# Expert stage of a hybrid conv/attention/expert kernel: query bias as one bf16 matmul of three parts, ScalarE's first differences moved ahead of the turned row, four maxima moved ahead of the picks

**Profile.** How to read it: one execution, slowest core, us unless ns; L and a number is a source line. 1 busy time by engine, 2 the same in 40 slices (tenths; PEclk the granted TensorE clock), 3 DMA queues, 4 the chain that set the end, 5 groups by cost and what they waited for, 6 DMA issues and landing times.

```text
span 4876.5 us, 70133 instructions
## 1 busy us (share of the span) xinstructions
PE 4270.8 (88%) x22978; PEld 2584.4 (53%) x22984; DVE 3571.9 (73%) x7669; ACT 2699.9 (55%) x3597; POOL 801.6 (16%) x389
## 2 busy tenths in 40 slices
PE   7999999999999999999979967789856777777783
PEld 3555555555555555555548844445424555555563
DVE  6888888888888888888652340434375999999997
ACT  3777777777777777777511122233312655655564
POOL 1222222222222222222210000000010221222122
PEclk9999999999999999999989987999977877877776
DMA  1000000000000000000300000000100000000000
GB/s 44 3 2 2 2 3 2 3 2 3 2 3 2 3 2 3 2 3 2 114 0 1 1 9 0 24 14 14 54 0 20 5 2 4 4 2 4 4 4 5
DMA packets 39953, 45.68 MB, mean 9 GB/s; under 512 B 20152, under 2 KB 29371, under 8 KB 38591
## 3 DMA queue, kind: packets, MB, share of 16 engines
q1 hardware_dynamic: 39152, 43.90, 2.9%
q10 hardware_dynamic: 720, 0.68, 0.0%
HBM read 35.76 MB, written 8.80 MB: 9 GB/s over the span
## 4 chain that ended last, share of the span: by engine, by line
PE 66%; issue 23%; DVE 4%; POOL 3%; ACT 3%; DMA 1%; DVEq 0%; ACTq 0%; SPq 0%; POOLq 0%
PE psum L1696 13%; PE psum L1707 10%; PE psum L1698 10%; PE psum L1697 10%; PE psum L1876 4%; PE psum L1682 3%; POOL late L710 3%; PE psum L1797 2%; PE psum L1796 2%; PE psum L1798 2%; PE psum L1909 2%; PE psum L1853 1%; PE psum L1790 1%; PE psum L1923 1%; PE psum L1939 1%
## 5 line engine op out<-in xcount | busy, mean ns | idle before, releaser
L1186 DVE SCALAR_TENSOR_TENSOR h_parts<-psum,h_parts 128x1024 fp32r<-128x1024 f32 x1024 | 1206.2, 1220 | 338.7 <-ACT h_parts L786 338.7
L786 ACT ACTIVATE h_parts<-psum 128x1024 fp32r<-128x1024 f32 x1024 | 995.0, 1024 | 550.7 <-PE psum L1682 550.6
L1696 PE MATMUL psum<-h_parts,w_parts 128*128 128x512 f32 x2044 | 899.3, 440 | 2.5 <-DVE h_parts L1186 2.5
L1698 PE MATMUL psum<-h_parts,w_parts 128*128 128x512 f32 x2044 | 808.8, 396 | 0.0
L1697 PE MATMUL psum<-h_parts,w_parts 128*128 128x512 f32 x2044 | 800.3, 392 | 0.0
L665 POOL TENSOR_TENSOR arena<-arena 128x1024 bf16<-128x1024 bf16 x256 | 489.2, 1911 | 1831.9 <-PE psum L1682 1180.2
L1193 DVE TENSOR_SCALAR arena<-psum,vec 128x512 f32<-128x512 f32 x1024 | 740.6, 750 | 0.4
L1696 PEld LDWEIGHTS psum<-h_parts,w_parts 128*128 128x128 f32 x2044 | 381.8, 187 | 612.2 <-issue 450.8
L792 ACT ACTIVATE arena<-psum,vec 128x512 f32<-128x512 f32 x1024 | 699.4, 691 | 5.9 <-PE psum L1698 2.7
L1707 PE MATMUL psum<-arena 128*32 128x512 f32 x4096 | 545.5, 605 | 0.9 <-ACT arena L792 0.9
L1698 PEld LDWEIGHTS psum<-h_parts,w_parts 128*128 128x128 f32 x2044 | 383.4, 188 | 89.9
(11 more groups left out here) (294 smaller groups left out, 5577.9 us busy)
## 6 DMA issues: line engine op xcount, KB each, us to landing
arena<-feature_parts SPq DMA_DIRECT2D x512, 2.2 KB
arena<-in_mlp_w SPq DMA_DIRECT2D x2, 4096.0 KB, 13.1
arena<-in_qkv_a SPq DMA_DIRECT2D x8, 768.0 KB, 4.2
arena<-in_x SPq DMA_DIRECT2D x4, 1024.0 KB, 9.9
position_bias<-arena SPq DMA_DIRECT2D x256, 16.0 KB
arena<-position_bias SPq DMA_DIRECT2D x8, 512.0 KB, 4.2
arena<-in_f_q_w SPq DMA_DIRECT2D x1, 4096.0 KB
out_x<-arena SPq DMA_DIRECT2D x16, 256.0 KB, 2.3
```

What stands on the lines that cost most here:

```text
L786: nc.scalar.activation(h1[:, g % 2, 0, two, :], ps[:, two, :], ACT.Relu).then_inc(s_hi_done, 1)
L1186: nc.vector.scalar_tensor_tensor(h1[:, g % 2, 1, two, :], ps[:, two, :], 0.0, h1[:, g % 2, 0, two, :].bitcast(F32), ALU.max, ALU.subtract) ...
L1696: mm(z, w1p[:, 0, :], hi, start=True, stop=False)
L1698: mm(z, w1p[:, 1, :], hi, start=False, stop=True).then_inc(s_z2_done, 1)
```

**Starting point.**

- median of 3 runs: 4878.61 us (4874.37 to 4890.3)
- the profiled execution: 4878.3 us, span 4876.5 us
- granted TensorE clock, mean over the span: 0.913 of full speed
- busy share of the span: TensorE 88%, weight loads 53%, VectorE 73%, ScalarE 55%, GpSimd 16%
- expert stage, 4200 to 4400 us: TensorE 158.34, VectorE 186.23, ScalarE 117.24, GpSimd 42.87 us busy; clock 0.78

**Task.**

```python
def _l2norm(x):
    n = jnp.sqrt(jnp.sum(x * x, axis=-1, keepdims=True))
    return x / jnp.maximum(n, 1e-12)
# b, s, d = 1, 2048, 512; H, QD, K, PK = 8, 256, 16, 256; HALF = 128
q = (hidden_states @ Wq.T + bq).reshape(b, s, H, QD)
mu = jnp.mean(q, axis=-1, keepdims=True)
var = jnp.mean((q - mu) ** 2, axis=-1, keepdims=True)
q = (q - mu) / jnp.sqrt(var + 1e-05) * ln_g + ln_b
q0, q1 = (q[..., :HALF], q[..., HALF:])
s0 = jnp.einsum('bshq,eq->bshe', _l2norm(q0), _l2norm(keys0))
s1 = jnp.einsum('bshq,eq->bshe', _l2norm(q1), _l2norm(keys1))
sc0, ix0 = jax.lax.top_k(s0, K)
sc1, ix1 = jax.lax.top_k(s1, K)
cs = (sc0[..., :, None] + sc1[..., None, :]).reshape(b, s, H, K * K)
ci = (ix0[..., :, None] + ix1[..., None, :]).reshape(b, s, H, K * K)
fs, pos = jax.lax.top_k(cs, K)
fi = jnp.take_along_axis(ci, pos, axis=-1)
w = jax.nn.softmax(fs, axis=-1)
down = expert_down[fi]
up = expert_up[fi]
inner = jnp.einsum('bsd,bshkd->bshk', hidden_states, down)
act = jax.nn.gelu(inner, approximate=False)
out = jnp.einsum('bshk,bshko->bso', act * w, up)
```

**Patch.** The query bias is split into three bf16 parts that sum to it: VectorE makes them before the attention, they go to a DRAM tensor, and come back as the first three rows of `BQ`, whose other rows are zero. The bias matmul of each bank then has a bf16 matrix of ones and the bf16 parts. ScalarE computes the absolute differences of its first one-hot group (16 instructions) before it copies the turned row, not after. VectorE takes four of the 16 first maxima before it waits for the turned picks, behind a wait for the first half of the scores and a small copy.

```diff
--- before.py
+++ after.py
@@ -78,6 +78,7 @@
 ACT_GROUPS = P // TG - DVE_GROUPS
 SUM_BANKS = (4, 6, 7, 4)
 PE_TAPS = 20
+AHEAD = 4
 
 
 
@@ -314,7 +315,10 @@
         IOTA2 = at(43392, 128, BF16).rearrange("p (e w) -> p e w", w=2)
         YO = at(43520, 512).rearrange("p (c t) -> p c t", c=CC)
         KT = at(7392, 512).rearrange("p (a e) -> p a e", a=2)
-        BQ = at(0, 2048)
+        BQ = at(0, 1024, BF16)
+        ONES16 = at(8032, P // 2, BF16)
+        QBR = [at(43904 + a, C * 4 // P) for a in (0, 16)]
+        QBP = at(43936, 24, BF16).rearrange("p (r j) -> p r j", r=3)
         LG = at(2048, 2)
         LB = at(2304, 2)
         VI = at(2560, 512).rearrange("p (h v k) -> p h v k", h=HEADS, v=2)
@@ -340,6 +344,7 @@
 
         FD = dram("feature_parts", [6, IMG, P, SIDE], BF16)
         WD = dram("first_layer_parts", [3, 3, P], BF16)
+        BQD = dram("query_bias_parts", [3, 4 * C], BF16)
         TD = dram("gate_logits", [BATCH, PIX])
         TD2 = dram("gate", [BATCH, PIX])
         BD = dram("position_bias", [IMG * P, PIX])
@@ -592,6 +597,7 @@
             sp.wait_ge(s_x2_done, 16 + 1)
 
             sp.dma_start(TW1, A["T_w1"].rearrange("(k p) o -> p k o", p=P)).then_inc(s_c_in, 16)
+            sp.dma_start(QBR[0], A["f_q_b"].rearrange("(p j) -> p j", p=P)).then_inc(s_w0_stored, 16)
             by_tile = lambda d: d.rearrange("b (t p) -> p (b t)", p=P)
             sp.wait_ge(s_tl_done, NBLK + 1)
             sp.dma_start(by_tile(TD), TL, allow_slow_non_contiguous=True).then_inc(s_td_stored, 16)
@@ -611,14 +617,17 @@
 
             sp.wait_ge(s_tl_mm, NBLK + 1)
             sp.dma_start(WOA, A["a_out_w"].rearrange("(k p) o -> p k o", p=P)).then_inc(s_woa_in, 16)
+            sp.wait_ge(s_idb_ready, 2)
+            sp.dma_start(BQD.rearrange("r (p j) -> p r j", p=P), QBP).then_inc(s_f_stored, 16)
             sp.wait_ge(s_pr_mm, 3 * UNITS)
             sp.dma_start(WQ, A["f_q_w"].rearrange("(k p) o -> p k o", p=P)).then_inc(s_d_in, 16)
             sp.dma_start(LOG, A["ln_out_g"].partition_broadcast(P)).then_inc(s_woa_in, 16)
             sp.dma_start(LOB, A["ln_out_b"].partition_broadcast(P)).then_inc(s_woa_in, 16)
 
             sp.wait_ge(s_xo_done, TILES + 1)
-            sp.wait_ge(s_bq_zero, 2)
-            sp.dma_start(BQ[0:1, :], A["f_q_b"].partition_broadcast(1)).then_inc(s_d_in, 16)
+            sp.wait_ge(s_bq_zero, 3)
+            sp.wait_ge(s_f_stored, 112)
+            sp.dma_start(BQ[0:3, :], BQD).then_inc(s_d_in, 16)
             for dst, name in ((LG, "f_ln_g"), (LB, "f_ln_b")):
                 sp.dma_start(dst, A[name].rearrange("(a p) -> p a", p=P), allow_slow_non_contiguous=True).then_inc(s_d_in, 16)
             sp.dma_start(KRAW, A["keys"]).then_inc(s_d_in, 16)
@@ -700,6 +709,7 @@
             pool.wait_ge(s_xo_done, TILES + 1)
             nc.gpsimd.memset(BQ, 0.0).then_inc(s_bq_zero, 1)
             nc.gpsimd.memset(ONES, 1.0).then_inc(s_bq_zero, 1)
+            nc.gpsimd.memset(ONES16, 1.0).then_inc(s_bq_zero, 1)
 
             def differences(i):
 
@@ -1030,18 +1040,20 @@
                 act.wait_ge(s_wt_mm, i + 1)
                 nc.scalar.copy(PICKA, ps[:, 5, 0:P]).then_inc(s_picka, 1)
 
+            def distances(i):
+
+                act.wait_ge(s_picka, i + 1)
+                for t in range(TG):
+                    a = TG * DVE_GROUPS + t
+                    ins = nc.scalar.activation(OHA[0][:, t, :], IOTA, ACT.Abs, scale=-1.0, bias=PICKA[:, a:a + 1])
+                ins.then_inc(s_abs_done, 1)
+
             def one_hot(i):
 
-                act.wait_ge(s_picka, i + 1)
                 for g in range(ACT_GROUPS):
-                    if g == 0:
-                        for t in range(TG):
-                            a = TG * DVE_GROUPS + t
-                            ins = nc.scalar.activation(OHA[g][:, t, :], IOTA, ACT.Abs, scale=-1.0, bias=PICKA[:, a:a + 1])
-                    else:
+                    if g:
                         act.wait_ge(s_apart_done, i * (ACT_GROUPS - 1) + g)
-                        ins = nc.scalar.activation(OHA[g], OHA[g], ACT.Abs)
-                    ins.then_inc(s_abs_done, 1)
+                        nc.scalar.activation(OHA[g], OHA[g], ACT.Abs).then_inc(s_abs_done, 1)
                     act.wait_ge(s_abs_done, i * ACT_GROUPS + (g + 1))
                     nc.scalar.activation(OHA[g], OHA[g], ACT.Relu, scale=-1.0, bias=v("one")).then_inc(s_oha_done, 1)
 
@@ -1057,6 +1069,7 @@
                     normalise_row(i + 1)
                 if not first:
                     stage_row(i - 1)
+                    distances(i - 1)
                 if not last:
                     act.wait_ge(s_in_mm, i + 1)
                     hidden(i + 1)
@@ -1087,6 +1100,7 @@
                 turn(i)
             turn(TILES - 1, last=True)
             stage_row(TILES - 1)
+            distances(TILES - 1)
             one_hot(TILES - 1)
             write_out(TILES - 1)
 
@@ -1318,6 +1332,12 @@
             nc.vector.tensor_scalar(TRE[0:BATCH, :], TRE[0:BATCH, :], sc[0:BATCH, 66:67], None, ALU.mult).then_inc(s_trp_done, 1)
 
             nc.vector.tensor_copy(IDB, ident[:, :]).then_inc(s_idb_ready, 1)
+            dve.wait_ge(s_w0_stored, 64)
+            step(nc.vector.tensor_copy(QBP[:, 0], QBR[0]))
+            step(nc.vector.tensor_tensor(QBR[1], QBR[0], QBP[:, 0], ALU.subtract))
+            step(nc.vector.tensor_copy(QBP[:, 1], QBR[1]))
+            step(nc.vector.tensor_tensor(QBR[0], QBR[1], QBP[:, 1], ALU.subtract))
+            nc.vector.tensor_copy(QBP[:, 2], QBR[0]).then_inc(s_idb_ready, 1)
 
             def maxima(n):
 
@@ -1411,12 +1431,12 @@
             step(nc.vector.tensor_copy(IOTA2, IOTA.unsqueeze(2).broadcast_to([P, P, 2])))
             step(nc.vector.tensor_copy(IOTA16[:, 0:CAND], IOTA[:, 0:CAND]))
 
-            def best(n, values, src, places, before=None, between=None):
+            def best(n, values, src, places, before=None, between=None, made=0):
 
                 for k in range(0, TOPK, 8):
                     if k and before:
                         before()
-                    for j in range(n):
+                    for j in range(0 if k else made, n):
                         ins = nc.vector.max(values(j, k), src(j))
                     step(ins)
                     if k and between:
@@ -1478,7 +1498,12 @@
 
             def turn(i, first=False, last=False):
 
+                values = lambda j, k: VI[:, j // 2, 0, TOPK * (j % 2) + k:TOPK * (j % 2) + k + 8]
                 if not first:
+                    dve.wait_ge(s_sc_out, i * 2 + 1)
+                    step(nc.vector.tensor_copy(sc[:, 93:94], v("one")))
+                    for j in range(AHEAD):
+                        nc.vector.max(values(j, 0), SC[:, j, :])
                     weights_and_one_hots(i - 1)
                 dve.wait_ge(s_sc_out, i * 2 + 2)
                 step(nc.vector.tensor_copy(sc[:, 92:93], v("one")))
@@ -1503,8 +1528,8 @@
                         shifts()
                     inverse_lengths()
 
-                best(H8, lambda j, k: VI[:, j // 2, 0, TOPK * (j % 2) + k:TOPK * (j % 2) + k + 8], lambda j: SC[:, j, :],
-                     lambda j, k: IX[:, TOPK * j + k:TOPK * j + k + 8], before=others)
+                best(H8, values, lambda j: SC[:, j, :],
+                     lambda j, k: IX[:, TOPK * j + k:TOPK * j + k + 8], before=others, made=0 if first else AHEAD)
                 nc.vector.tensor_copy(VI[:, :, 1, :], IX.rearrange("p (h k) -> p h k", h=HEADS)).then_inc(s_best_done, 1)
                 dve.wait_ge(s_best_done, i + 1)
                 dve.wait_ge(s_rn_ready, i + 1)
@@ -1986,7 +2011,7 @@
                 if not first:
                     pe.wait_ge(s_sc_out, t * 2)
                 for n in range(4):
-                    mm(ps[:, n, :], ONES, BQ[:, n * BLK:(n + 1) * BLK], start=True, stop=False)
+                    mm(ps[:, n, :], ONES16, BQ[:, n * BLK:(n + 1) * BLK], start=True, stop=False)
                     for c in range(CC):
                         ins = mm(ps[:, n, :], HS[:, c, :], WQ[:, c, n * BLK:(n + 1) * BLK], start=False, stop=(c == CC - 1))
                 ins.then_inc(s_q_mm2, 1)
```

**After the run.** The kernel now needs 0.66% less time.

| | before | after |
|---|---|---|
| median, us | 4879.41 (4 runs, 4874.37 to 4890.3) | 4848.28 (4 runs, 4847.21 to 4850.72) |
| ratio, 95% interval | | 0.9934 [0.9917, 0.9951] |
| span of the profiled execution | 4876.5 | 4845.4 |
| granted TensorE clock, whole span | 0.913 | 0.908 |

What follows compares the result with a forecast made beforehand. The prediction took VectorE to bound the expert stage's turn: 0.9 + 1.3 = 2.2 us a turn, 31 us over 14 full turns, less about 1 us of preparation, about 30 us. It forecast 4849 us, range 4838 to 4867.

Steps and rivals of the forecast that it cites:

- The size of the bias matmuls: TensorE's queries, expert stage: a bf16 bias matmul instead of two f32 instructions saves 0.65 us a bank, 2.6 us a turn.
- the maxima's 0.9 us: Expert stage: four maxima moved into VectorE's wait for the turned picks bring it to the first sums 0.9 us earlier.
- 1.3 us for a shorter wait for the first sums: Expert stage: TensorE's sums come about 2.2 us earlier, VectorE 0.9 us earlier; its 1.8 us wait falls to about 0.5.
- The total of 2.2 us: Gain per turn of the expert stage: 0.9 + 1.3 = 2.2 us, bounded by 2.7.
- what the maxima save VectorE: Wait for the turned picks: filled by four maxima (1.33 us); 1.1 us less 0.2 us for the copy's step saves 0.9 us.
- The differences: ScalarE's 16 differences (4.79 us) ahead of the turned row's copy delay it and the queries 0.3 to 0.5 us on average.
- the 1 us forecast for the preparation: Before the attention: preparing the bias parts costs about 1 us.
- 31 were forecast for them: Expert stage: 2.2 us a turn over 14 full turns gives 31 us.
- The way to the other side: Expert stage: TensorE gets the lower clock for longer, turns grow 1 to 2 us, about 4898 us; slower had chance 0.06.

**Why the prediction was right on the time, and where its steps were wrong.**

The prediction gave 4849 us; 4848.28 us were measured, and 31 us of gain against about 30.

**Main cause.** In a turn of the expert stage VectorE waited 1.93 us for its first sums, which TensorE could only make after the queries. The bf16 bias takes 2.67 us out of TensorE's list ahead of these sums (17.98 to 15.31 us a turn), and 2.05 us of that came back as a shorter turn: 70.28 to 68.23 us with the whole change, 28.2 us over 15 turns. The other 0.6 us went to a later turned row, as told below. With the bf16 bias alone the kernel had 0.9941 [0.9924, 0.9958] of the time before, against 0.9934 [0.9917, 0.9951] for the whole change, and with the bf16 bias matmuls issued four times, so that they last as long as the f32 ones, 0.9991 [0.9981, 1.0001]. Without any bias matmul a turn was 68.40 us, no shorter than the 68.16 us with the bf16 bias alone: once VectorE's wait is used up, what TensorE saves ahead of the sums is spare.

**The size of the bias matmuls was right.** The prediction took 0.65 us a bank, 2.6 us a turn, from a half of an f32 matmul (0.43 us) and the means of 605 and 384 ns. Measured were 2.67 us, and the bf16 bias shows 379 ns. In the timelines the f32 bias of a bank starts 0.86 us ahead of the bank's products (the first pair of lines, from the kernel before), and the bf16 bias 0.21 us ahead of them (the second pair, from the kernel after):

```profile
4220.68 1.02 PE L1989 MATMUL psum<-arena 128*128 128x512 f32 x2
4221.54 3.60 PE L1991 MATMUL psum<-arena 128*128 128x512 f32 x8
```

```profile
4207.21 0.38 PE L2014 MATMUL psum<-arena 128*128 128x512 bf16 x1
4207.42 3.60 PE L2016 MATMUL psum<-arena 128*128 128x512 f32 x8
```

The Trainium skill, "FP8 and Floating Point Precision" (Matmul Precision), has true FP32 as four passes through the array; the change from 0.86 us to 0.21 us a bank agrees. The Trainium skill, "TensorE: Matmul & The Clock Gate" (Part 1), gives 215.7 ns from start to start for a bf16 matmul of 512 columns at the high clock; the 0.21 us here, at a granted clock of 1.00, agree.

**The step that failed: the maxima's 0.9 us.** The prediction took VectorE for the bound of the turn and added two gains, 0.9 us for four maxima moved into VectorE's wait for the turned picks, and 1.3 us for a shorter wait for the first sums. VectorE and TensorE meet at the first sums, and the later one sets the time. It was TensorE before, with VectorE waiting 1.93 us, and still is after, with 0.46 us. So the turn moved by what TensorE moved, 2.04 us, and VectorE's earlier arrival only left some wait behind. The total of 2.2 us came out all the same, because the 1.3 us were TensorE's 2.2 us less VectorE's 0.9: the two terms add up to TensorE's whatever the maxima save, and the maxima's share of it was wrong. With the maxima and the differences moved and the f32 bias kept, the kernel took 1.001 [1.0001, 1.002] of the time before, and the wait for the first sums grew to 2.75 us. With the maxima alone put back in their old place a turn was 0.19 us longer in the mean (68.42 us). Where TensorE was early enough, moving them gave the same: 68.16 us with the bf16 bias alone, 67.97 us in 11 of 14 turns with the bias and the maxima.

**Also mis-sized: what the maxima save VectorE.** It reached the sums 0.57 us earlier (25.78 to 25.21), not 0.9. The filled wait was 1.09 us long, but the next work on the weights now starts 1.84 us after VectorE's last, 0.75 us later than before. In one turn these were 0.34 us in which VectorE waits for nothing that the profile shows, 0.15 us of the copy, 0.04 us of a gap and 1.33 us of the four maxima. The 12 maxima left save 1.30 us (5.32 - 4.02). The prediction took 0.2 us for all that comes with the copy.

**The differences.** The prediction let them hold the turned row's copy by 0.3 to 0.5 us. The copy came 0.63 us later (7.54 to 8.17 us), but none of that is the hold, since the copy waits 0.34 us for TensorE after the differences are done. It is TensorE's own work ahead of it at a lower granted clock: 0.51 us in the inner products and the turned row (6.10 to 6.61 us), and 0.12 us in the transposes of the picks, which now take the longer time in every turn. So the term was near the delay that came, but for a wrong reason, and that is luck. The hold is there when TensorE is quicker: with only the maxima put back, the copy started 0.4 us after TensorE had the row ready. With the differences put back in their old place the kernel had 0.9932 [0.9915, 0.9948] of the time before, so they gave nothing. They do end ScalarE's one-hots 2.8 us earlier (30.19 to 27.40 us), which nothing in this kernel was waiting for in most turns; in three of 14 turns with the differences put back a wait of 0.7 to 0.8 us stood ahead of the fourth sums.

**Left out of the sum.** The first tile, from the first queries to its weights, took 7.6 us less. Shorter bias matmuls are a part. Another is the clock: the second half of that tile's score matmuls took 3.70 us at a granted clock of 1.00, where the same 16 instructions took 5.98 before at 0.61. The stretch was 112.3 to 114.7 us in the three profiled kernels whose bias matmuls are long, and 107.1 to 111.6 us in the five where they are short or left out, so the bias has a part in it; how much of the 7.6 us is not shown. The stages ahead were 5.4 us later. Over the six profiled kernels with the preparation of the parts their end lies between 3672.4 and 3685.0 us, over the two without it at 3671.8 and 3673.0 us; with that spread the 1 us forecast for the preparation is neither shown nor ruled out. But for that 1 us the forecast left both stretches out, and they cancel all but 2.2 us of each other. The turns gave 28.2 us where 31 were forecast for them, and these 2.2 us, with 0.7 us less after the last tile's weights, made that up. That the time was met to 1 us is in this part luck too.

**The way to the other side.** A lower TensorE clock was named as the strongest way to be slower. It came in part: the lower clock took 0.6 us a turn against the kernel before (0.51 us in the inner products and the turned row, 0.12 us in the transposes of the picks), not 1 to 2 us, and the shorter bias matmuls outweighed it.

**What to carry to other kernels.**

Where two engines meet at a semaphore, work out the arrival of each at that point and take the later one; don't add what each saves. The wait that the waiting engine shows there (1.9 us here, of which 0.14 us stayed in every turn) is what the late one can give back before the waiting engine bounds the turn; the bf16 bias alone gave back 1.8 us so, and 0.3 us more because the turned picks came sooner. Work moved into another wait of the engine that waits was worth nothing here while that wait lasted, and about 0.2 us a turn after it. An f32 matmul of a constant by a bias ahead of a group of products could here be a bf16 matmul of three parts for a quarter of the time (0.86 to 0.21 us).

**What the runs showed of the hardware.**

In the kernel before, the same 36 TensorE instructions (inner products and the turned row) took 5.21 to 6.82 us from turn to turn, at a mean granted clock over them of 0.81 to 0.61. At 1.00 throughout they took 4.27 us in one turn of the kernel with only the maxima put back, and 4.28 us in one turn of the kernel with only the f32 bias put back. Windows of one turn (start and end, length, busy PE, PEld, DVE, ACT, POOL with instructions, granted clock, DMA share, GB/s), with the weights ready at 4331.18 in the whole change and 4330.64 with the bias alone:

```profile
4307.18:4311.18 4.00, 4.00 (x13) 3.23 (x12) 3.90 (x19) 2.44 (x2) 0.00 (x0) 0.60 0.00 0
...
4331.18:4333.18 2.00, 1.59 (x6) 1.19 (x7) 1.62 (x7) 0.43 (x2) 0.00 (x0) 0.50 0.00 0
```

```profile
4306.64:4310.64 4.00, 4.00 (x27) 3.66 (x25) 3.90 (x19) 2.29 (x2) 0.00 (x0) 1.00 0.00 0
...
4330.64:4332.64 2.00, 1.59 (x10) 1.35 (x11) 1.15 (x6) 0.89 (x2) 0.00 (x0) 0.90 0.00 0
```

With the bias alone the stretch 24 to 20 us ahead of the weights ran at a granted clock of 1.00, 2.4 GHz, and the inner products began at a mean of 0.90; with the whole change the same stretches had 0.60, mostly the lower level of 1.2 GHz, and 0.50, all of it the lower level. Two of the kernels settle into a pattern that repeats: 6.4 to 6.6 us for the 36 instructions in every turn of the whole change, 5.7 to 5.9 us in every turn with the bias alone; before it was 5.2 to 6.8 us in changing order. The whole change's gain includes a loss of 0.74 us on that stretch against the bias alone (6.61 and 5.87 us), and it was not expected that two moves off TensorE would change what clock it gets. Over the four executions of each, the mean granted clock of the whole span was 0.908 to 0.911 with the whole change and 0.911 to 0.915 with the bias alone, which leans the same way. With the bf16 bias and either move alone the mean of the stretch is 5.9 us; why the bias and both moves together settle at the lower clock stays open.
